# Value products of sixteen heads in one block over four quarters of the array, with a new order of work

### What does this kernel compute?

```python
def local_attention(q, k, v):          # heads of 64, windows of 32 tokens
    ...
    sim = jnp.einsum('bhwie,bhwje->bhwij', bq, bk2) * QK_SCALE   # own window and the one before
    sim = jnp.where(mask, -jnp.finfo(sim.dtype).max, sim)
    attn = jax.nn.softmax(sim, -1)
    out = jnp.einsum('bhwij,bhwje->bhwie', attn, bv2)            # the value products
    return out.reshape(b, h, n, d)
...
x = x + tanh(g_xattn) * cross_attention(ctx, layernorm(x))
h = layernorm(x)
for i in range(6):
    h = attn_layer(shift_tokens(h), Wqkv[i], q_scale[i], k_scale[i], Wo[i]) + h
    h = ffn_layer(shift_tokens(h), ln_g[i], ln_b[i], W1[i], b1[i], W2[i], b2[i]) + h
x = x + tanh(g_ffn) * h
```

### What does the change do?

The value products of a unit become one block for all 16 heads. A product of heads 2p + s, p = 2e + o, still contracts over rows 64s..64s+63, but now writes the columns 64o..64o+63: into `bank_o` for s = 0 and into a turn of `bank_a` for s = 1. So the order of the heads in oT is another, and the output weight `wo` is loaded in four pieces to match. There is one block, one leading one-column product and one wait per unit, where there were two of each; the number of products is the same.

```diff
-        T_ORDER = [("p1", -2), ("x", 1), ("k0", 0), ("p0", -1), ("q0", 0), ("q1", 0), ("k1", 0), ("p1", -1),
-                   ("x", 2), ("q0", 1), ("k0", 1), ("p0", 0), ("q1", 1), ("n0", -2), ("n1", -2), ("k1", 1)]
-
-        A_ORDER = [("m0", -4), ("m1", -4), ("q1", 0), ("k1", 0), ("v1", 0), ("v0", 0), ("q0", 1), ("k0", 1),
-                   ("q1", 1), ("k1", 1), ("v0", 1), ("v1", 1), ("q0", 2), ("k0", 2)]
+        T_ORDER = [("x", 1), ("q0", 0), ("p0", -1), ("k0", 0), ("q1", 0), ("n0", -4), ("n1", -4), ("p1", -1),
+                   ("k1", 0), ("x", 2), ("q0", 1), ("q1", 1), ("p0", 0), ("k0", 1), ("k1", 1), ("p1", 0)]
+        A_ORDER = [("v1", -1), ("q1", 0), ("k1", 0), ("o", -2), ("v0", 0), ("v1", 0), ("q0", 1), ("k0", 1),
+                   ("m0", -4), ("m1", -4), ("q1", 1), ("k1", 1), ("o", -1), ("v0", 1), ("q0", 2), ("k0", 2)]
...
             def load_wo(layer):
-                w = w_o[ds(layer, 1), :, :].rearrange("a (c p) n -> p (a c) n", p=P)
-                sp.dma_start(wo[:, :, :], w).then_inc(w_ol, 16)
+                w = w_o[ds(layer, 1), :, :].rearrange("a (e o s d) n -> o s d (a e) n", o=2, s=2, d=HD)
+                for o in range(2):
+                    for s in range(2):
+                        sp.dma_start(wo[HD * o:HD * o + HD, PG * s:PG * s + PG, :], w[o, s]).then_inc(w_ol, 16)
...
             def slot_v(q, d):
 
                 par = d % 2
-                for b, name in AR.latest(["v0", "v1"], q, d):
-                    sp.wait_ge(A_read[b], 2 * AR.after(name, q, d))
+                b = AR.bank("v1", q, d)
+                sp.wait_ge(A_read[b], 2 * AR.after("v1", q, d))
                 for s in range(2):
...
             def copy_o(q, d, g):
-                act.wait_ge(O_filled, 2 * (2 * q + d) + g + 1)
-                act.activation(oT[:, d % 2, PG * g:PG * (g + 1), :], bank_o[:, :].rearrange("p (a n) -> p a n", a=PG),
-                               ACT.Copy).then_inc(O_copied, 1)
+                b = AR.bank("o", q, d)
+                act.wait_ge(A_filled[b], AR.after("o", q, d))
+                ins = act.activation(oT[:, d % 2, PG * g:PG * (g + 1), :],
+                                     [bank_o, bank_a[b]][g][:, :].rearrange("p (a n) -> p a n", a=PG), ACT.Copy)
+                if g == 0:
+                    ins.then_inc(O_copied, 1)
+                else:
+                    ins.then_inc(A_read[b], 2)
...
-            def attend(q, d, g):
+            def attend(q, d):
                 par = d % 2
-                n = 2 * (2 * q + d) + g
-                due(pe, O_copied, n)
-                pe.wait_ge(T_copied[TR.bank(f"p{g}", q, d)], TR.after(f"p{g}", q, d))
-                if g == 0:
-                    pe.wait_ge(v_slotted[par], 64 * (q + d // 2) + 64)
+                b = AR.bank("o", q, d)
+                due(pe, O_copied, 2 * q + d)
+                due(pe, A_read[b], 2 * AR.before("o", q, d))
+                for bt, n in TR.latest(["p0", "p1"], q, d):
+                    pe.wait_ge(T_copied[bt], TR.after(n, q, d))
+                pe.wait_ge(v_slotted[par], 64 * (q + d // 2) + 64)
 
                 pe.matmul(bank_o[:, 0:1], ident_b[:, :], ident_b[:, 0:1], start=True, stop=True)
                 rows = [[vn[0:64, par, 0, :], vs[0:64, par, 1, :], vs[0:64, par, 0, :]],
                         [vs[64:128, par, 0, :], vs[64:128, par, 1, :], vn[64:128, par, 1, :]]]
-                for p in range(PG):
-                    c = HD * (PG * g + p)
+                for e in range(G * PG // 2):
                     for i, (queries, _) in enumerate(SEGMENTS):
                         for s in range(2):
-                            r = slice(64 * s, 64 * s + 64)
-                            ins = pe.matmul(bank_o[r, P * p + queries.start:P * p + queries.stop], rows[s][i][:, c:c + HD],
-                                            pT[r, g, p, queries], start=True, stop=True)
-                ins.then_inc(O_filled, 1)
+                            for o in range(2):
+                                p = 2 * e + o
+                                ins = pe.matmul([bank_o, bank_a[b]][s][64 * o:64 * o + 64, P * e + queries.start:P * e + queries.stop],
+                                                rows[s][i][:, HD * p:HD * p + HD], pT[64 * s:64 * s + 64, p // PG, p % PG, queries],
+                                                start=True, stop=True)
+                ins.then_inc(A_filled[b], 1)
 
             def project(q, d, k):
 
                 i, n = d % 2, INNER // P
                 if k == 0 and i == 0:
-                    pe.wait_ge(w_ol, 16 * ((2 * q + d) // NB) + 16)
+                    pe.wait_ge(w_ol, 64 * ((2 * q + d) // NB) + 64)
                     pe.wait_ge(y_new, q + d // 2 + NP)
-                if k % 2 == 0:
-                    pe.wait_ge(O_copied, 2 * (2 * q + d) + k // 2 + 1)
+                if k == 0:
+                    pe.wait_ge(O_copied, 2 * q + d + 1)
+                if k == 2:
+                    pe.wait_ge(A_read[AR.bank("o", q, d)], 2 * AR.after("o", q, d))
                 for c in (2 * k, 2 * k + 1):
                     ins = pe.matmul(bank_c[:, D * i:D * (i + 1)], oT[:, i, c, :], wo[:, c, :], start=(c == 0), stop=(c == n - 1))
```

More of the change, by code:

```diff
@@ L219, in gated_stack @@
         P_normed = sem("probs_normed")
-        O_filled = sem("o_filled")
         O_copied = sem("o_copied")
@@ L544, in body @@
             def body(q):
[L545 to L550, removed]
                 if on(q, 0):
@@ L560, in body @@
                     add_q(q, 0, 1)
+                if on(q, -4):
+                    ln_rsqrt(q - 2)
                 if on(q, 0):
@@ L570, in body @@
                     add_q(q, 1, 0)
+                if on(q, -4):
+                    add_bias(q - 2)
                 if on(q, 1):
@@ L582, in body @@
                     add_k(q, 1, 1)
-                if on(q, -2):
-                    ln_rsqrt(q - 1)
                 if on(q, 1):
@@ L588, in body @@
                     scale_k(q, 1, 1)
+                if on(q, 1):
+                    rsqrt_q(q, 1, 1)
+                if on(q, 2):
+                    add_q(q, 2, 0)
             for q in range(Q_FIRST, Q_LOOP[0]):
@@ L770, in body @@
             def body(q):
+                if on(q, -1):
+                    copy_v(q, -1, 1)
+                if on(q, 1):
+                    copy_x(q, 1)
+                if on(q, -1):
+                    softmax_exp(q, -1, 0, 0)
+                if on(q, -1):
+                    softmax_exp(q, -1, 0, 1)
+                if on(q, 0):
+                    square(q, 0, 1, 0)
+                if on(q, -1):
+                    softmax_exp(q, -1, 1, 0)
+                if on(q, 0):
+                    copy_q(q, 0, 0)
+                if on(q, 0):
+                    square(q, 0, 1, 1)
+                if on(q, -2):
+                    copy_o(q, -2, 0)
+                if on(q, -2):
+                    copy_o(q, -2, 1)
+                if on(q, -1):
+                    softmax_exp(q, -1, 1, 1)
+                if on(q, 0):
+                    copy_v(q, 0, 0)
+                if on(q, 0):
+                    copy_k(q, 0, 0)
+                if on(q, 0):
+                    copy_q(q, 0, 1)
+                if on(q, 0):
+                    copy_v(q, 0, 1)
+                if on(q, -4):
+                    copy_xn(q - 2)
+                if on(q, 1):
+                    square(q, 1, 0, 0)
+                if on(q, 0):
+                    copy_k(q, 0, 1)
+                if on(q, 1):
+                    square(q, 1, 0, 1)
                 if on(q, -4):
@@ L774, in body @@
                     gelu(q - 2, 0)
-                if on(q, 1):
-                    copy_x(q, 1)
+                if on(q, 2):
+                    copy_x(q, 2)
                 if on(q, -4):
                     gelu(q - 2, 1)
[L779 to L814, removed]
                 if on(q, 0):
                     softmax_exp(q, 0, 0, 0)
+                if on(q, 1):
+                    square(q, 1, 1, 0)
                 if on(q, 0):
@@ L819, in body @@
                 if on(q, 1):
-                    square(q, 1, 1, 0)
-                if on(q, 1):
                     square(q, 1, 1, 1)
-                if on(q, 1):
-                    copy_k(q, 1, 0)
                 if on(q, 1):
@@ L828, in body @@
                     softmax_exp(q, 0, 1, 0)
[L829 to L832, removed]
+                if on(q, -1):
+                    copy_o(q, -1, 0)
+                if on(q, -1):
+                    copy_o(q, -1, 1)
                 if on(q, 1):
@@ L836, in body @@
                     softmax_exp(q, 0, 1, 1)
-                if on(q, -2):
-                    copy_xn(q - 1)
+                if on(q, 1):
+                    copy_v(q, 1, 0)
+                if on(q, 1):
+                    copy_k(q, 1, 0)
                 if on(q, 1):
                     copy_k(q, 1, 1)
-                if on(q, 0):
-                    copy_o(q, 0, 0)
```

(136 more changed lines are left out.)

### What did one profiled run look like?

The page is one execution under the profiler, slowest core; times in us unless marked ns, Lnnn a source line. Parts: engine busy times, 40 slices in busy tenths (PEclk is TensorE's granted clock), DMA queues, the critical chain, the costliest instruction groups (busy, mean ns, idle before and its releaser), DMA issues.

```text
span 2007.9 us, 77949 instructions
## 1 busy us (share of the span) xinstructions
PE 1866.8 (93%) x29236; PEld 1376.9 (69%) x29332; DVE 1554.0 (77%) x3205; ACT 1534.0 (76%) x5067; POOL 1452.7 (72%) x1094
## 2 busy tenths in 40 slices
PE   4886899999999999999999999999999999999996
PEld 3564677677677677777776776776776776776775
DVE  3775887887878878878878878778778878788873
ACT  2443787887887888888888788888878878878874
POOL 1003877877877877878878878878788788778771
PEclk9787999999999999999999999999999999999998
DMA  5000101102101102101112111011111011111011
GB/s 157 11 1 11 33 24 33 31 21 63 52 21 31 31 21 73 42 25 27 31 31 63 42 31 31 22 42 52 42 31 31 21 47 47 42 31 31 22 34 33
DMA packets 53461, 73.58 MB, mean 37 GB/s; under 512 B 9217, under 2 KB 22683, under 8 KB 53281
## 3 DMA queue, kind: packets, MB, share of 16 engines
q1 hardware_dynamic: 52236, 71.66, 13.0%
q10 hardware_dynamic: 1172, 1.21, 0.2%
HBM read 21.46 MB, written 1.05 MB: 11 GB/s over the span
## 4 chain that ended last, share of the span: by engine, by line
PE 58%; DVE 19%; issue 18%; ACT 3%; POOL 1%; DVEq 1%; ACTq 0%; POOLq 0%
PE bank L1450 16%; PE bank L1507 14%; PE bank L1431 10%; PE bank L1546 7%; PE bank L1520 6%; DVE rope_u L1076 5%; PE bank L1483 3%; DVE ss L1085 3%; DVE xn L1150 2%; DVE rope_t L1074 2%; ACT sq L700 2%; DVE probs L1116 1%; ACT oT L744 1%; DVE st L1135 1%; DVE pT L1109 1%
## 5 line engine op out<-in xcount | busy, mean ns | idle before, releaser
L727 ACT ACTIVATE probs<-bank,nb,rs 128x64 f32<-128x64 f32 x1536 | 609.5, 447 | 9.0 <-DVE nb L1102 4.6
L1450 PE MATMUL bank<-wqkv,xsT 128*128 128x512 f32 x1152 | 589.5, 614 | 21.7 <-ACT sq L700 13.1
L509 POOL TENSOR_TENSOR qr<-rope_t,rope_u 128x512 f32<-128x512 f32 x192 | 250.1, 1303 | 196.7 <-ACT sq L700 196.7
L727 ACT ACTIVATION_READ_ACCUMULATOR probs<-bank,nb,rs 128x1 f32 x1536 | 382.2, 249 | 0.0
L1074 DVE TENSOR_TENSOR rope_t<-bank,tabs 128x512 f32<-128x512 f32 x384 | 263.7, 687 | 135.8 <-PE bank L1450 135.0
L521 POOL TENSOR_TENSOR rs<-ss,neghalf 128x8 f32<-128x8 f32 x192 | 315.7, 1644 | 56.6 <-DVE ss L1088 51.2
L516 POOL TENSOR_TENSOR k<-rope_t,rope_u 128x512 f32<-128x512 f32 x192 | 279.8, 1457 | 65.8 <-ACT sq L700 65.8
L533 POOL TENSOR_TENSOR rs<-ss,neghalf 128x8 f32<-128x8 f32 x192 | 314.9, 1640 | 0.0
L1507 PE MATMUL bank<-pT,xp 64*64 64x32 f32 (+1 forms) x3072 | 306.8, 228 | 0.0
L1507 PE MATMUL bank<-pT,xpT 64*64 64x32 f32 (+1 forms) x6144 | 304.5, 217 | 1.9 <-issue 1.9
L700 ACT ACTIVATE sq<-bank 128x512 f32<-128x512 f32 x384 | 221.5, 609 | 97.6 <-DVE rope_u L1076 97.4
(11 more groups left out here) (151 smaller groups left out, 3208.3 us busy)
## 6 DMA issues: line engine op xcount, KB each, us to landing
xpT<-xp SPq DMA_DIRECT2D x384, 128.0 KB, 2.4
wqkv<-in_L_ffn_Wqkv SPq DMA_DIRECT2D x36, 256.0 KB, 2.9
wo<-in_L_ffn_Wo SPq DMA_DIRECT2D x6, 512.0 KB, 3.9
ctx_g<-in_ctx SPq DMA_DIRECT2D x4, 512.0 KB, 4.9
w<-in_L_ffn_W SPq DMA_DIRECT2D x6, 341.0 KB, 2.9
mask_r<-in_mask_BxS_fk ACTq DMA_DIRECT2D x1, 1024.0 KB
out<-x SPq DMA_DIRECT2D x4, 256.0 KB, 3.5
w<-in_L_ffn_W SPq DMA_DIRECT2D x6, 128.0 KB
```

What stands on the lines that cost most here:

```text
L509: pool.tensor_tensor(qr[:, g, :], tc_[:, 0, :], uc[:, 0, :], ALU.add).then_inc(summed, 1)
L727: ins = act.activation(probs[:, g, p, s, :], bank_s[s][:, c:c + SLOTS], ACT.Exp, bias=nb[:, g, p, s:s + 1], scale=rs[:, par, g, 0, h:h + 1 ...
L1450: pe.matmul(bank_a[b][:, :], xsT[:, d % 2, :], rhs, start=True, stop=True).then_inc(A_filled[b], 1)
```

### How fast was the old version?

| | |
|---|---|
| time, median of 3 | 2001.98 us (lowest 2001.89) |
| profiled execution | 2009.67 us, its span 2007.9 us |
| TensorE matmul (PE) busy | 1866.8 us, 93% |
| weight load (PEld) | 1376.9 us, 69% |
| VectorE (DVE) | 1554.0 us, 77% |
| ScalarE (ACT) | 1534.0 us, 76% |
| GpSimd (POOL) | 1452.7 us, 72% |
| mean granted TensorE clock | 0.976 |

### What did the forecast say?

TensorE was taken to bound the kernel where the change acts. A body saves 3.7 us of its work, less 0.7 us of waits: 3.0 us, 144 us over 48 bodies; 2002 - 144 + 4 = 1862 us, range 1815 to 1930 us.

### What happened to the run time?

The kernel now needs 2.4% less time.

| | before | after |
|---|---|---|
| time, median | 2004.56 us | 1955.31 us |
| ratio | 1 | 0.9757, 95% interval 0.9737 to 0.9777 |
| profiled execution, its span | 2009.67, 2007.9 us | 1955.56, 1953.8 us |
| TensorE busy | 1866.8 us, 93% | 1741.6 us, 89% |
| ScalarE busy | 1534.0 us, 76% | 1536.5 us, 79% |

A forecast was written before the change was run, and what follows sets the result against it.

The forecast's parts named there:

- The halving of the products: Value products: four quarters of the array instead of two bring a unit of 96 passes from 3.04 to 1.52 us.
- The sign that the rate was not held by issue: Score products run at 11.6 ns a pass, so issue does not hold the value products' passes at 31.7 ns.
- 3.7 us less work for TensorE a body: Steady body of two units: 2 x 1.52 + 2 x 0.17 + about 0.3 us saved, leaving TensorE 32.3 us of work.
- 2 x 0.17 us for leading products: Ahead of the value products: one leading product fewer per unit, two a body, saves 0.17 us each.
- about 0.3 us for drains: At the end of the value products: one drain fewer per unit saves TensorE about 0.3 us a body.
- 0.7 us turned into waits: Steady body: of the 3.7 us of TensorE work saved, 0.7 us become waits, leaving 3.0 us a body.
- the other three engines then stand at over 90%: Steady body after the change: ScalarE, GpSimd and VectorE are over 90% busy, so order and latency decide more.
- 4 us for fill and drain: Start and end of the kernel: the deeper pipeline costs about 4 us in all.
- The strongest way to the other side: Banks shared with q, k and v products, held until ScalarE's copy: a 4 us stall a body gives about 2015 us.

### Why was the prediction wrong?

The forecast was 1862 us in a range of 1815 to 1930 us; measured were 1955.31 us, a ratio of 0.9757 (0.9737 to 0.9777). Direction right, size three times too large.

**The main cause of the measured gain.** The value products run on four quarters of the array instead of two: 96 passes take 1.53 us instead of 3.04 us in two blocks. With the new order and the single block kept but the products put back on two quarters, the kernel took 2058.6 us. So in this order the quarters are worth 103 us, and the rest of the change, on two quarters, costs about 55. The four quarters in the old order were not run.

**The main cause of the shortfall.** The forecast missed by 93 us. 53 us are 1.10 us in each of 48 bodies: the sum took off more TensorE work than there was to take off, and TensorE now waits for ScalarE's list. 38 us come at the five layer changes, where TensorE waits for transfers that stand late in the list of the engine that issues them.

**The halving of the products: right.** 1.52 us a unit was predicted from the old 1.52 us a half block, and 1.53 us was measured. The sign that the rate was not held by issue was there in the score products, at 11.6 ns a pass on eight pieces of the array; the value products now run at 15.9 ns a pass. The Trainium skill's "TensorEngine Tiling (Array Packing)", section "Key Properties", says that different tiles can load weights and multiply in parallel, and this halving agrees.

**"3.7 us less work for TensorE a body": failed.** Its busy time fell by 2.74 us (35.98 to 33.24), and this is 0.96 of the 1.10 us that a body fell short. The products themselves gave their 3.0 us. The other two terms of the sum, 2 x 0.17 us for leading products and about 0.3 us for drains, did not arrive. A leading product lasts 0.17 us, but three of a body's four already ran under the work ahead of them. The chain of waits of the kernel before, then of the changed one (start, us, what):

```profile
1000.73 0.00 PE bank L1499
...
1012.05 0.00 PE bank L1499
...
1017.71 0.17 PE bank L1499
```

```profile
991.99 0.16 PE bank L1508
```

Where each line is counted only for the time that no earlier product covers, the leading products took 0.19 us a body before and take 0.34 us now, with nothing running ahead of either. By the same count the q, k and v products grew from 11.09 to 11.81 us: three times a body one of them begins after an idle time of about 0.5 us, and its first two passes then add about 1.11 us to the chain, where behind other work two passes can add as little as 0.86. The transposes and the MLP's first product gave 0.6 us back. The q, k and v group over one body, before and after (busy us, mean ns | idle before):

```profile
L1450 PE MATMUL bank<-wqkv,xsT 128*128 128x512 f32 x24 | 12.1, 608 | 0.4 <-ACT xp L706 0.2 <-ACT sq L700 0.2
```

```profile
L1456 PE MATMUL bank<-wqkv,xsT 128*128 128x512 f32 x24 | 12.7, 617 | 1.5 <-ACT xp L707 0.5 <-DVE uT L1165 0.5 <-issue 0.5
```

**"0.7 us turned into waits": nearly the size, and what holds them.** TensorE's idle time grew by 0.84 us a body. With the lesser saving of work the body shrank by 1.90 us where 3.0 us were forecast. ScalarE's list holds much of this: with the transfers of the layer changes issued early, and without the row sums of the exponentials, which takes 2.8 us of ScalarE's busy time away and no step of TensorE's, the body fell from 35.35 to 34.1 us. TensorE's idle time fell by 0.85 us in that and its busy time by 0.40. ScalarE was busy only 30.6 of 35.4 us, so its share did not show this; the chain of waits did, in which TensorE waits at the end of 10 us of exponentials and copies. The prediction's "the other three engines then stand at over 90%" does not fit its own sum: in a body of 34.3 us they would stand at 87 to 89%.

**The layer changes: missing from the sum, the second large error.** The prediction allowed 4 us for fill and drain and took all other bodies as alike. Five of them take 7 to 8 us more, 38.4 us in all. SyncE, the engine that issues these transfers, keeps a list too, and SyncE's list was not reordered with the others. At a new layer the transfers that shift the values of a unit stand behind the load of w2, which waits for the MLP's last product. Before, that product was followed by 6.4 us of other work on TensorE ahead of the next value products (521.22 to 527.60 us at the first layer change), which hid the transfers. In the new order the value products follow at once. Now TensorE stands idle for 5.6 us there, and the granted clock falls to 0.50. With these transfers issued ahead of the loads of w1 and w2 the kernel took 1918.25 us, 37 us less. That the pipeline is deeper, or that the output weight comes in four pieces, plays no part in it: both stayed.

**The sum again**, by the spans of the profiled executions: from 2007.9 us, 48 bodies less 1.90 us each are -91, the layer changes +38; that gives 1955.1, and 1953.8 was measured. So nothing shows the 4 us that the prediction gave to a longer fill and drain; an effect of that size would not stand out, as three of the four runs before already lie from 2001.89 to 2007.14 us. With the transfers early and the row sums left out, both losses largely gone, one run took 1866.5 us.

**The strongest way to the other side** was a stall at the shared banks behind ScalarE's copies, by 4 us a body. It exists in a small size: TensorE waits 0.50 us a body for the copy of v, and less work in ScalarE's list shortened the body by 1.25 us.

### What carries over to other kernels?

When TensorE's list is reordered, go through the list of the engine that issues transfers too, and at the rare turns (a new layer, a new tile) above all: a transfer that stands behind a wait for step X must not be needed right after step X. Work out a saving for the steady body and for each rare event by themselves, since a stall of 5.6 us, with the lower clock behind it, five times in a run took back two fifths of what 48 bodies had gained. Take a short step's cost from the chain and not from its duration: four steps of 0.17 us cost 0.19 us together, since three of them were hidden, and halving their number saved nothing. And where all engines are busy for over 80% of a body, look for the chain through the second engine before crediting the first with its whole saving.

### What did the hardware show?

- Passes of the value products in float32, on pieces of 64x64, went from 31.7 ns each on two quarters to 15.9 ns on four, with the duration of one nearly unchanged (216 to 227 ns before, 221 to 232 after): twice as many run at once at no loss.
- An exponential of 128x64 whose row sum is read out costs ScalarE less than its two records suggest: 32 reads of 242 ns a body are 7.7 us by their durations, and dropping them took 2.8 us of busy time away, 0.09 us each.
- Within a stall of 5.6 us the granted clock fell to 0.50 and stayed there for 7.5 us behind it, and the first value products then took 2.71 instead of 1.53 us.
